# Plain gate and up products in place of split ones, in a fused attention and expert block

## The edit

Gate and up become one f32 product each, of the weights as they were loaded and the rows as they were turned. The rounding and the remainders of weights and rows go from VectorE, with their buffers and semaphores; the turned rows are copied once. The slice that the splitting of weights took in VectorE's count goes to the other work. TensorE waits for the copy of the rows and no more for split weights. Gate and up fill the same banks, and what follows them is the same.

```diff
-        xs_hi, xs_lo = (sb(n, [P, ST], F32R)[:] for n in ("xs_hi", "xs_lo"))
-        w_hi, w_lo = (sb(n, [P, 3, 2, P], F32R)[:] for n in ("w_hi", "w_lo"))
+        xsT = sb("xsT", [P, ST])[:]
...
                 elif kind == "x":
-                    V.tensor_copy(xs_hi, src[:, 0:ST]).then_inc(s["xs_hi_ready"], 1)
-                    dve.wait_ge(s["xs_hi_ready"], args[0] + 1)
-                    V.tensor_tensor(xs_lo, src[:, 0:ST], xs_hi.bitcast(F32), ALU.subtract).then_inc(s["lent_read"], 1)
+                    V.tensor_copy(xsT, src[:, 0:ST]).then_inc(s["lent_read"], 1)
...
-            def split_weights(n):
-                k, (i0, m) = n // 3, IC[n % 3]
-                dve.wait_ge(tile_loaded[k % TB], 32 * (k // TB + 1))
-                w = w_ex[k % TB][:, 0:2 * I].rearrange("p (u i) -> p u i", u=2)[:, :, i0:i0 + m]
-                V.tensor_copy(w_hi[:, n % 3, :, 0:m], w).then_inc(s["w_hi_ready"], 1)
-                dve.wait_ge(s["w_hi_ready"], n + 1)
-                V.tensor_tensor(w_lo[:, n % 3, :, 0:m], w, w_hi[:, n % 3, :, 0:m].bitcast(F32), ALU.subtract
-                                ).then_inc(s["w_split"], 1)
...
-                if st + 1 in GU_AT:
-                    split_weights(GU_AT[st + 1])
-                    slices -= 1
...
                 if c == 0:
-                    pe.wait_ge(s["xs_hi_ready"], k + 1)
+                    pe.wait_ge(s["lent_read"], PLACE["x", (k,)] + 1)
                 if n > 1:
                     pe.wait_ge(s["h_ready"], n - 1)
-                pe.wait_ge(s["w_split"], n + 1)
                 for u in range(2):
-                    hi, lo = (w[:, n % 3, u, 0:m] for w in (w_hi, w_lo))
-                    for i, (w, xs) in enumerate(((hi, xs_hi), (lo, xs_hi), (hi, xs_lo))):
-                        if c == 0 and u == 0 and i == 2:
-                            pe.wait_ge(s["lent_read"], PLACE["x", (k,)] + 1)
-                        last = M(bank(GU_BANK + n % 2)[0:m, u * ST:(u + 1) * ST], w, xs, start=(i == 0), stop=(i == 2))
+                    at = u * I + IC[c][0]
+                    last = M(bank(GU_BANK + n % 2)[0:m, u * ST:(u + 1) * ST], w_ex[k % TB][:, at:at + m], xsT,
+                             start=True, stop=True)
```

More of the change, by code:

```diff
@@ L248, in block_program @@
             scores_ready exp_done pv_done o_free o_rec
-            xs_hi_ready w_hi_ready w_split gu_psum tanh_done gate_done h_ready
+            gu_psum tanh_done gate_done h_ready
             norm2_ready norm_ready epi_dve fss_ready x0_ready last_fss last_norm2 last_norm last_x0 y_added out_ready out_stored""".split()
```

## The computation

```python
xn = layernorm(x)                                   # 4096 tokens of 128
logits = einsum('th,eh->te', xf, w_router)          # xf: xn as rows
topw, topi = top_k(softmax(logits), 2)              # topw divided by its sum
gate = silu(einsum('th,eih->eti', xf, w_gate))      # E=8, I=352, H=128
up = einsum('th,eih->eti', xf, w_up)
down = einsum('eti,ehi->eth', gate * up, w_down)
out = einsum('eth,te->th', down, combine)
return x + attention(xn) + out
```

## The kernel as it stood

| | before |
|---|---|
| median of 3 | 719.68 us |
| the profiled execution | 721.22 us, span 719.4 us |
| TensorE products, busy | 673.9 us (94%) |
| ScalarE busy | 548.6 us (76%) |
| VectorE busy | 441.8 us (61%) |
| TensorE busy, 190 to 250 us | 59.52 of 60 us |
| 250 to 350, 350 to 450 us | 96.31 and 99.67 of 100 us |
| 450 to 550, 550 to 640 us | 96.18 of 100 and 89.39 of 90 us |
| VectorE busy, 350 to 450 us | 68.00 of 100 us |
| granted TensorE clock, 190 to 690 us | 1.00 |

### Its profile

One profiled execution on the slowest core, in us unless ns is written; L12 is line 12 of the kernel. 1 busy time (PEld: TensorE's weight loads), 2 busy tenths in 40 slices (PEclk: granted clock), 3 DMA queues, 4 the chain that ended last, 5 costly groups with the idle time before them and its releaser, 6 DMA issues.

```text
span 719.4 us, 13248 instructions
## 1 busy us (share of the span) xinstructions
PE 673.9 (94%) x4828; PEld 312.0 (43%) x4828; DVE 441.8 (61%) x1235; ACT 548.6 (76%) x677; POOL 275.7 (38%) x544
## 2 busy tenths in 40 slices
PE   4899989999999999999999999998999999999993
PEld 2434223323355554445555555444455555532231
DVE  7775715352376676676766658586666575823656
ACT  5567797888788877757777888685777778889982
POOL 2027777777014524625321362453351217340000
PEclk9799999999999999999999999999999999999997
DMA  4349113254703232261552322415337314116100
GB/s 132 118 133 333 57 34 111 69 178 134 240 18 134 91 101 96 85 201 49 175 182 75 121 87 78 147 47 176 108 99 244 90 47 143 44 60 264 59 1 29
DMA packets 34704, 82.48 MB, mean 115 GB/s; under 512 B 5933, under 2 KB 11188, under 8 KB 34641
## 3 DMA queue, kind: packets, MB, share of 16 engines
q1 hardware_dynamic: 29520, 72.67, 30.6%
q0 software_dynamic: 4544, 8.44, 3.5%
q10 hardware_dynamic: 576, 0.53, 0.2%
HBM read 49.16 MB, written 33.36 MB: 115 GB/s over the span
## 4 chain that ended last, share of the span: by engine, by line
PE 65%; POOL 15%; DVE 8%; ACT 5%; issue 5%; DMA 1%; SPq 0%; POOLq 0%; DVEq 0%
PE ps L1418 23%; PE ps L1436 13%; PE ps L1407 12%; POOL expert_in L483 8%; PE ps L1380 7%; PE ps L1316 5%; ACT ex L619 4%; PE ps L1355 2%; POOL rtmp_pool L268 2%; POOL rtmp_pool L269 1%; PE ps L1393 1%; DMA expert_in<-xn_rows,slot 1%; DVE qkT L767 1%; DVE qkT L769 1%; PE ps L1442 1%
## 5 line engine op out<-in xcount | busy, mean ns | idle before, releaser
L619 ACT ACTIVATE ex<-ps 128x1024 f32<-128x1024 f32 x512 | 493.7, 1022 | 143.1 <-PE ps L1407 139.6
L1418 PE MATMUL ps<-ex,vaug 128*9 128x512 f32 x2048 | 270.9, 601 | 1.7 <-DVE osb L1076 0.8
L1407 PE MATMUL ps<-qst,kst 32*128 32x512 f32 x1024 | 169.1, 499 | 11.4 <-ACT ex L619 9.0
L1407 PEld LDWEIGHTS ps<-qst,kst 32*128 32x128 f32 x1024 | 67.9, 183 | 238.4 <-ACT ex L619 225.8
L503 POOL DMA_INDIRECT expert_out<-ys_s,y_at x78 | 80.7, 1035 | 180.8 <-DVE ys_s L787 158.2
L1436 PE MATMUL ps<-xs_hi,w_hi 128*128 128x256 f32 (+1 forms) x234 | 77.0, 329 | 1.8 <-DVE hT L1094 1.8
L483 POOL DMA_INDIRECT expert_in<-xn_rows,slot x64 | 62.9, 982 | 19.8 <-issue 19.5
L1436 PE MATMUL ps<-xs_hi,w_lo 128*128 128x256 f32 (+1 forms) x234 | 65.7, 281 | 0.0
L1436 PE MATMUL ps<-xs_lo,w_hi 128*128 128x256 f32 (+1 forms) x234 | 65.6, 280 | 0.0
L1380 PE MATMUL ps<-w_ex,hT 128*128 128x128 f32 (+1 forms) x468 | 62.6, 283 | 0.0
L1076 DVE COPY osb<-ps 128x512 f32<-128x512 f32 x32 | 22.1, 691 | 61.8 <-PE ps L1418 61.8
(11 more groups left out here) (230 smaller groups left out, 609.7 us busy)
## 6 DMA issues: line engine op xcount, KB each, us to landing
w_ex<-wpack SPq DMA_DIRECT2D x39, 544.0 KB, 3.6
parts<-qkT SPq DMA_DIRECT2D x64, 256.0 KB
kst<-parts SPq DMA_DIRECT2D x12, 512.0 KB, 4.9
qst<-parts SPq DMA_DIRECT2D x12, 512.0 KB, 6.3
xs_s<-expert_in SPq DMA_DIRECT2D x39, 129.0 KB, 3.7
expert_in<-w_ex SPq DMA_DIRECT2D x9, 512.0 KB, 9.0
xn_rows<-expert_out SPq DMA_DIRECT2D x4, 512.0 KB, 7.0
v_all<-expert_out SPq DMA_DIRECT2D x4, 512.0 KB, 7.8
```

Source lines behind the costliest of these rows:

```text
L619: A(ex[:, st % 2, 2 * hp:2 * hp + 2, :], ps[:, 2 * hp:2 * hp + 2, :], ACT.Exp, scale=DH ** -0.5, bias=SHIFT).then_inc(s["exp_done"], 1)
L1407: last = M(ps[:, h, :], kst[n % 2][rows, kb * P:(kb + 1) * P], qst[n % 2][rows, qh * QH:(qh + 1) * QH], start=True, stop=True)
L1418: last = M(bank(O_BANK)[32 * h:32 * h + VA, :], vaug[:, n // GB % 2, kb, at:at + VA], ex[:, st % 2, h, :], start=(kb == 0), stop=(kb == JT ...
```

## Expected

The prediction took TensorE to bound the kernel from about 190 to 640 us: 719.7 + 20 for longer chunks - 5 from earlier VectorE work = about 735 us, with 8 in 10 between 727 and 742.

## Measured

Change in run time: +0.88%.

The changed kernel has a median of 727.85 us (724.59 to 729.19, five runs), the kernel before 719.92 us beside it (five runs): a ratio of 1.0088 with a 95% interval of 1.0061 to 1.0116, so 4.4 to 8.4 us slower, 6.3 in the middle. The profiled executions lie 5.9 us apart (727.1 and 721.22 us, spans 725.4 and 719.4 us).

The account below looks back on a forecast made before the run.

Parts of the forecast that it names:

- The price of a chunk: Gate and up on TensorE: four plain records take 0.98 us, 0.17 more in each of 117 chunks, 20 us.
- The forecast's rival: Plain 256-column records on TensorE run closer, four no longer than the six; VectorE's relief decides, about 715 us; faster 0.08.
- That the length of gate and up adds to every step: Gate and up stand between scores and weighted sums in TensorE's in-order stream, so their length adds: 20 us over 117 chunks.
- That VectorE's relief gives back 5 us: VectorE loses weight splitting (38.0 and 48.1 us) and one row operation 39 times; its earlier work may return some 5 us.
- That nothing else moves onto the path: From 190 to 640 us no other work joins the path, as weights are loaded three tiles ahead; no added time.

## Looking back

### Why the prediction was right in direction and wrong in size

The forecast was 735 us, a cost of 20 us on TensorE less 5 us given back. Measured were 727.85 us, 7.9 us above the kernel before by the medians and 6.3 by the ratio (1.0088). The time lies at the lower edge of the stated 727 to 742 us, and the cost is 0.4 to 0.5 of the 15 us forecast.

The main cause of the slowdown is the array time of plain f32 products, as forecast. A plain 128 x 256 product is two records that start 0.22 us apart, where an fp32r one starts 0.12 us after the other; four plain records and the hand-over take 0.97 us where six fp32r ones took 0.82, and the 117 chunks hold TensorE's stream for 117.4 us instead of 100.5. With the plain products and all of VectorE's splitting kept, the kernel took 731.93 us, 1.0142 of the time before (720.7 us beside it): the products alone make it slower.

The numbers below are of the stretch with experts, from the first gate-and-up product to the last (192 to 631 us before the change). A product's slot is the time from its start on TensorE to the start of the next kind of product.

- **The price of a chunk: nearly right, 3 us too high in all.** Forecast were 0.98 us for the plain products of a chunk, 0.17 more than before, and 20 us in all. The median chunk took 0.97, 0.15 more, and the sum grew by 16.9 us. The forecast's rival, that four plain records are no longer than six fp32r ones, did not come.
- **That the length of gate and up adds to every step: the step that failed.** The length of gate and up was to add to every step whole, since TensorE was busy for 99.67 of the 100 us from 350 to 450 us while ScalarE waited for it 106.7 us from 190 to 640 us. Both numbers are sums over unlike steps. In two of eight steps, each behind a short step (2.32 us, a chunk and nothing more between scores and weighted sums), TensorE reached the next scores before the second exponential had freed the banks of their second half, and that half started 0.2 us late, 26 times in all; the four score products lasted 0.71 us there instead of 0.51. The longer chunks filled most of this wait: with the plain products and the splitting kept it fell from 5.3 to 1.3 us, and the scores' slots from 75.4 to 70.6 us; the steps in question kept their 2.53 and 2.71 us. With the second exponential cut from 1.02 to 0.86 us (part of its columns left out), the unchanged kernel took 715.97 us and the changed one 725.31; the stretch lost 4.5 us in the first and 1.5 in the second. So the waits ended with ScalarE and were mostly filled after the change. Of 16.8 us of longer chunks, 11.0 reached the end.
- **That VectorE's relief gives back 5 us: right.** With the six fp32r products of a chunk kept and the splits after the first tile left out the stretch was 4.6 us shorter (716.86 us for the kernel). Between the plain products with and without splitting it was 4.4 us (731.93 and 727.85 us). TensorE's waits for VectorE account for it: those in which queries, keys and values are to be turned, and two chunks that waited 0.8 to 1.0 us for the result of an earlier chunk. With plain products and splitting kept they are 5.8 us in the list of waits, without the splitting 1.1.
- **That nothing else moves onto the path: right.** All other slots in the stretch stayed within 0.1 us, and the granted clock was 1.00 from 190 to 690 us in both.

The sum for the stretch is then 16.9 of longer chunks, less 4.4 of VectorE's relief and 5.9 of waits filled, 4.0 of them for exponentials and most of the rest for VectorE: 6.6 us. The medians lie 7.9 us apart, and the interval of the ratio, 4.4 to 8.4 us, holds both.

The busy share misled because the 0.2 us waits lie inside groups of overlapping records and leave no idle time. The Trainium skill (Perfetto Trace Analysis, section Identifying the Most-Contended Engine) says that the busy share of matmuls is a poor measure of how close one is to the limit, as they are pipelined. The trace agrees: seven of the 26 waits lie in the 100 us of which TensorE is busy for 99.67. The list of waits is no better: before the change it has 0.8 us of waiting for exponentials from 190 to 640 us, and the scores' slots fell by 4.6 us when the exponential was cut.

### What to carry to other kernels

Price a product by the distance between the starts of its records, not by how many products there are: here three fp32r products of 256 columns (0.36 us) were cheaper than one plain f32 product (0.44). Before adding a new length to a step, look at each kind of step for a second loop that is nearly as long; here scores, two exponentials and scores again took 2.5 us against 2.3 us of TensorE work in the short steps, two of eight, and about a quarter of the added length (4.0 of 16.8 us) vanished behind them. Compare the length of one group of products across steps: a group that lasts 0.71 us here and 0.51 us there has a wait inside that no list of idle times shows.

### What the runs showed that was not expected

A wait of TensorE inside a group of four score products leaves the engine fully busy in the profile: 26 waits of 0.2 us show in the length of the group and of the slot, and almost not at all in the waits. The gain of freeing VectorE hardly depended on which products TensorE ran (4.4 us with plain, 4.6 with fp32r ones), while the gain of a shorter exponential did (1.5 and 4.5 us).
